# Regrouping the output products of an attention step on TensorE: block 3 with cross, block 0 with block 1

## The chip, the core and the metric

The kernel runs on one core of a Trainium2 chip. The metric is the device time of one execution in microseconds (us); lower is better. The time before is a median over three runs.

## The reference

A transformer layer on x of shape 8 x 512 x 256 with a context of 8 x 64 x 128. First attention (causal self-attention and cross-attention, 16 heads of 16 channels, softmax over keys), then a mixture of 64 experts of which each token takes 3.

```python
q, k, v = heads(xn @ Wq + bq), heads(xn @ Wk + bk), heads(xn @ Wv + bv)
y  = softmax(causal(q k^T) / 4) v                  # 512 x 512 scores per head
y += softmax(qc kc^T / 4) vc                       # 512 x 64 scores per head, keys from the context
x  = x + y @ Wp + bp
logits = layernorm(x) @ gate_w + gate_b            # top 3 of 64 experts, softmax over these 3
x  = x + sum over a token's experts of gate * (gelu(xn @ w1[e] + b1[e]) @ w2[e] + b2[e])
```

## The kernel before, in words

The program has three stages: `project` (projections, up to about 143 us), `attend` (attention, output projection and routing, to about 665 us) and `experts` (to the end). The change is in the TensorE program of `attend`, lines 840 to 1026.

**Steps.** `attend` works through 32 steps in order, one for each batch row and each group of G = 4 heads; everything is unrolled. It is a software pipeline: in step s, TensorE computes for step s the scores by query (`a`), for step s-2 the scores by key (`b`), for step s-3 the output products (`o`), and for steps s-7 to s-9 the routing of 128 tokens (`r[0]` to `r[2]`).

**Units.** A step has 13 units, k = 0 to 12. In each unit TensorE takes scores by query of unit k (L856, L859 and L867), whose maxima VectorE (DVE) takes from PSUM (L1117, L1130), and then scores by key of unit k (L901, and L894 for the cross keys in units 11 and 12), whose exponentials ScalarE (ACT) takes (L1048). Units 0 to 10 are self-attention, 11 and 12 cross. Both kinds of scores use two PSUM banks in turn. So unit k may start only when the maxima of unit k-2 are done:

```python
g = NA * (a.s - 1) + k                  # L844, NA = 13
wait(pe, a_max, g - 1)                  # L849: maxima of all units up to g-2
```

The same holds for scores by key and exponentials (L887).

**Output products.** For 4 heads at once, `outputs(a, j)` (L905) multiplies the exponentials of key block j by the values; the products of key block 0 have 512 columns, of block 1 384, of block 2 256 and of block 3 128. Each head's output has 32 partitions, so the four heads lie side by side in the array's columns. `cross_outputs` (L917) does the same for the cross keys with 512 columns. All accumulate in PSUM banks 6 and 7 and are counted by `o_done`. They are float32, and the profile shows two matmul records for each (x8 is 4 heads). GpSimd (POOL) masks the exponentials ahead of them (L776). After cross, ACT copies the sums (L1050), TensorE transposes them at unit 6 (L927), and VectorE divides by the denominators in its own unit 7, between the maxima of units 7 and 8 (L1144, L1148).

**VectorE's order.** VectorE's program (L1215) has the same 13 units: maxima of unit k, then small pieces of the routing or the division behind fixed units. Behind unit 9 it takes `bn_stats` (L1246) and the largest gate logits (L1165); behind unit 12 five small ones.

**Where the output products stood.** TensorE's `step` (L983) fixed the place of each: block 2 behind unit 0, block 3 behind unit 1, cross behind unit 2, block 0 of the next one behind unit 9 and block 1 behind unit 11.

Of the kernel before, what the change touches and what calls it, by code (L numbers as in the profile page):

```python
# [45 lines left out]
def wait(eng, sem, value):  # L46

    if not isinstance(value, int) or value > 0:
        eng.wait_ge(sem, value)
# [564 lines left out]
def attend(nc, blk, ps, ident, identb, qk, cks, vs, cvs, maskb, tri, loads, qk_in, v_in, c_in, route_in, parts_out, v_out,  # L614
# [15 lines left out]
    with ExitStack() as st:  # L630
# [57 lines left out]
        def block(j):  # L688
            return pt[:, G * OFF[j]:G * OFF[j] + G * WID[j]].rearrange("p (h n) -> p h n", h=G)
# [151 lines left out]
        def _(pe):  # L841
            def scores_by_query(a, k):

                g = NA * (a.s - 1) + k  # L844
                bank = A_BANK + g % 2
                if k == 0:
                    pe.wait_ge(qk_in[a.u], a.uses(4, 16 * QK_LOADS) + 16 * QK_LOADS)

                wait(pe, a_max, g - 1)  # L849
                if k < 11:  # L850
                    t = 0 if k < 1 else 1 if k < 3 else 2 if k < 7 else 3
                    first, count = ((0, 4), (0, 2), (2, 2), *((h, 1) for h in range(4)), *((h, 1) for h in range(4)))[k]
                    w = P * (t + 1)
                    for i in range(count):
                        h = first + i
                        mm = pe.matmul(ps[:, bank, i * w:(i + 1) * w], qk[0:KQ, a.u, Q, h, t * P:(t + 1) * P], qk[0:KQ, a.u, K, h, 0:w],  # L856
                                       start=True, stop=(t > 1))
                        if t < 2:
                            mm = pe.matmul(ps[:, bank, i * w + t * P:(i + 1) * w], identb[:], maskb[:], start=False, stop=True)  # L859
                else:  # L860
                    if k == 11:
                        pe.wait_ge(c_in[a.b % 2], 16 * C_LOADS * (a.b // 2 + 1))
                    for i in range(2):
                        t = 2 * (k - 11) + i
                        for h in range(G):
                            at = (i * G + h) * SC
                            mm = pe.matmul(ps[:, bank, at:at + SC], qk[0:KQ, a.u, CQ, h, t * P:(t + 1) * P],  # L867
                                           cks[0:KQ, a.b % 2, a.u * G + h, :], start=True, stop=True)
                mm.then_inc(a_psum, 1)

            def maxima_to_rows(a):
                pe.wait_ge(m_split, a.s)

                wait(pe, mT_ready, a.s - 1)
                if a.back(LAG - 1).exists:
                    pe.wait_ge(yT_ready, a.back(LAG - 1).s)
                if a.back(LAG + 1).exists:
                    pe.wait_ge(xnT_ready, a.back(LAG + 1).s)
                pe.transpose(ps[0:mT.shape[0], T_BANK, 0:P // 2].bitcast(BF16), mparts[:].rearrange("p i m -> p (i m)"), identb[:]
                             ).then_inc(mT_psum, 1)  # L880

            def scores_by_key(a, k):

                g = NB * (a.s - 1) + k
                bank = B_BANK + g % 2

                wait(pe, b_exp, g - 1)  # L887
                if k == 0:
                    pe.wait_ge(m_in[a.u % 2], a.uses(2, 16) + 16)
                if k >= FIRST[4]:  # L890
                    r = k - FIRST[4]
                    for i in range(2):
                        h = 2 * r + i
                        mm = pe.matmul(ps[i * SC:(i + 1) * SC, bank, :], cks[0:KM, a.b % 2, a.u * G + h, :], qk[0:KM, a.u, CQ, h, :],  # L894
                                       start=True, stop=True)
                else:
                    j = 0 if k < FIRST[1] else 1 if k < FIRST[2] else 2 if k < FIRST[3] else 3
                    count = (1, 1, 2, 4)[j]
                    for i in range(count):
                        h = (k - FIRST[j]) * count + i  # L900
                        mm = pe.matmul(ps[:, bank, i * WID[j]:(i + 1) * WID[j]], qk[0:KM, a.u, K, h, j * P:(j + 1) * P],  # L901
                                       qk[0:KM, a.u, Q, h, j * P:S], start=True, stop=True)
                mm.then_inc(b_psum, 1)

            def outputs(a, j):  # L905

                pe.wait_ge(masked, NT * (a.s - 1) + j + 1)
                if j == 0:

                    wait(pe, oT_read, a.s - 1)  # L910
                    pe.wait_ge(v_in[a.u], a.uses(4, 16) + 16)
                for h in range(G):
                    mm = pe.matmul(ps[h * HD:(h + 1) * HD, O_BANK, j * P:S], vs[:, a.u, j].rearrange("p o d g -> p (o d g)")[:, h::G],  # L913
                                   block(j)[:, h, :], start=(j == 0), stop=(j == NT - 1))
                mm.then_inc(o_done, 1)

            def cross_outputs(a):  # L917
                pe.wait_ge(b_exp, NB * a.s)

                wait(pe, oT_read, a.s - 1)  # L920
                for h in range(G):
                    mm = pe.matmul(ps[h * HD:(h + 1) * HD, O_BANK + 1, :],  # L922
                                   cvs[:, a.b % 2, h % 2, a.u].rearrange("p o d r -> p (o d r)")[:, h // 2::2], ptc[:, h // 2, :],
                                   start=True, stop=True)
                mm.then_inc(o_done, 1)
# [8 lines left out]
            def y_by_channel(r, m):  # L934

                pe.wait_ge(y_ready, U * (r.b + 1))
                wait(pe, mT_ready, min(m.s - 1, TOTAL))
                wait(pe, yT_ready, r.s - 1)
                wait(pe, xnT_ready, r.s - 2)
                for c in range(KC):  # L940
                    mm = pe.transpose(ps[:, T_BANK, c * P:(c + 1) * P], y_all[:, r.b % 2, r.u, c * P:(c + 1) * P], ident[:])
                mm.then_inc(yT_psum, 1)
# [34 lines left out]
            def places(r):  # L977
                pe.wait_ge(hot_ready, r.s)
                wait(pe, place_read, r.s - 1)
                pe.matmul(ps[:, R_BANK, 0:E], before[:], chosen[:, r.u, :], start=True, stop=False)  # L980
                pe.matmul(ps[:, R_BANK, 0:E], ones[:], sofar[:, r.u, :], start=False, stop=True).then_inc(place_psum, 1)

            def step(a):  # L983
                m, b, o = a.back(1), a.back(2), a.back(3)
                r = [a.back(LAG + k) for k in range(DEPTH)]
                for k in range(NA):
                    if a.exists:
                        scores_by_query(a, k)
                    if b.exists:
                        scores_by_key(b, k)  # L990
                    if k == 0 and o.exists:
                        outputs(o, 2)
                    if k == 1 and o.exists:
                        outputs(o, 3)
                    if k == 1 and a.s == TOTAL + 3:
                        biases_by_unit()
                    if k == 1 and r[0].exists:
                        y_by_channel(r[0], m)
                    if k == 1 and r[2].exists:
                        places(r[2])  # L1000
                    if k == 2 and o.exists:
                        cross_outputs(o)
                    if k == 3 and m.exists:
                        maxima_to_rows(m)
                    if k == 5 and r[0].exists:
                        projection(r[0])
                    if k == 6 and o.exists:
                        outputs_by_token(o)
                    if k == 7 and r[1].exists:
                        normal_by_channel(r[1], m)  # L1010
                    if k == 9 and r[1].exists:
                        gate_logits(r[1])
                    if k == 9 and b.exists:
                        outputs(b, 0)
                    if k == 11 and b.exists:
                        outputs(b, 1)

            def biases_by_unit():

                pe.wait_ge(b1_in, 16)  # L1020
                pe.wait_ge(b_exp, NB * TOTAL)
                for g in range(E * FC // P):
                    mm = pe.transpose(ps[:, B_BANK + 1, g * P:(g + 1) * P], b1_rows[:, g, :], ident[:])
                mm.then_inc(b1_psum, 1)

            unrolled(TOTAL, EXTRA, step)

        @blk.scalar
# [441 lines left out]
```

## Time and profile before

| | |
|---|---|
| time, median of 3 runs (lowest, highest) | 1137.4 us (1133.06, 1138.84) |
| the profiled execution's own time | 1138.47 us |
| its span, first to last instruction | 1136.7 us |
| TensorE busy | 1048.1 us (92%) |
| VectorE busy | 771.1 us (68%) |
| ScalarE busy | 729.4 us (64%) |
| GpSimd busy | 567.2 us (50%) |
| mean granted TensorE clock | 0.961 of full speed |

The profile is one execution. Starts are measured; the ends of matmuls are modelled, and matmuls overlap in the array, so the length of a matmul group is best read from its start to the start of what follows it. PE is TensorE's matmuls, PEld its weight loads, DVE is VectorE. "Idle before" and the name behind "<-" tell how long an engine stood still before an instruction and what ended that.

### The profile page before, as it was taken

How to read it: one execution, taken by the hardware profiler on the slowest of the kernel's cores; microseconds unless marked ns; L12 is line 12 of the kernel's file. 1: busy time of each engine (PE TensorE's matmuls, PEld its weight loads, DVE VectorE, ACT ScalarE, POOL GpSimd, SP SyncE). 2: the span in 40 equal slices, each digit the busy share in tenths (PEclk: the TensorE clock that was granted, in tenths of full speed). 3: DMA queues.
4: the chain of work that ended last, by engine and by line, in shares of the span. 5: the costliest groups of instructions: out<-in, count | busy, mean ns of one | idle time of the engine just before them, and what ended most of it. 6: DMA issues, size and time to landing. Idle time of an engine off the chain costs nothing.

```text
span 1136.7 us, 25331 instructions
## 1 busy us (share of the span) xinstructions
PE 1048.1 (92%) x8340; PEld 784.0 (69%) x8340; DVE 771.1 (68%) x1796; ACT 729.4 (64%) x1500; POOL 567.2 (50%) x674
## 2 busy tenths in 40 slices
PE   4888888899999999999998649999999999999996
PEld 3677634445555555555554339999999999999996
DVE  4777486668888888888875426666666666666663
ACT  3677525656666666666665238777777777777773
POOL 2577523325555555555556544433455554655452
PEclk9999969999999999999999559999999999999998
DMA  5678987788889888988849108999999999999992
GB/s 175 186 246 232 284 182 95 103 111 118 133 116 132 122 132 121 132 124 129 123 119 292 56 26 275 335 332 329 331 348 334 336 331 337 334 334 333 332 335 45
DMA packets 212639, 241.30 MB, mean 212 GB/s; under 512 B 53006, under 2 KB 187613, under 8 KB 212547
## 3 DMA queue, kind: packets, MB, share of 16 engines
q1 hardware_dynamic: 195810, 222.05, 76.4%
q0 software_dynamic: 15552, 17.30, 8.0%
q8 instruction: 45, 0.74, 0.3%
q10 hardware_dynamic: 1188, 0.85, 0.3%
q14 instruction: 44, 0.36, 0.1%
HBM read 197.70 MB, written 41.68 MB: 211 GB/s over the span
## 4 chain that ended last, share of the span: by engine, by line
PE 79%; DVE 5%; SPq 4%; issue 3%; DMA 3%; ACT 3%; POOL 2%; DVEq 0%; POOLq 0%; ACTq 0%
PE ps L1354 20%; PE ps L913 7%; PE ps L856 7%; PE ps L1369 6%; PE ps L1371 5%; PE ps L1370 5%; PE ps L901 5%; PE ps L954 3%; PE ps L922 3%; PE ps L931 2%; PE ps L410 2%; DVE masked_scores L1117 2%; PE ps L894 2%; PE ps L974 2%; PE ps L867 1%
## 5 line engine op out<-in xcount | busy, mean ns | idle before, releaser
L1048 ACT ACTIVATE pt<-ps 128x512 f32<-128x512 f32 (+1 forms) x352 | 194.1, 567 | 155.9 <-PE ps L901 155.1
L1320 POOL DMA_INDIRECT out_rows<-yg,tab x64 | 147.1, 2299 | 219.5 <-DMA out_rows<-yg,tab 189.7
L1354 PE MATMUL ps<-xgT,w_sb 128*128 128x128 f32 x2048 | 241.4, 277 | 0.0
L1354 PEld LDWEIGHTS ps<-xgT,w_sb 128*128 128x128 f32 x2048 | 236.0, 194 | 0.0
L1429 DVE TENSOR_TENSOR w_lo<-w_sb,w_hi 128x2048 fp32r<-128x2048 f32 x64 | 146.7, 2293 | 60.2 <-ACT w_hi L1394 60.2
L1394 ACT CAST w_hi<-w_sb 128x2048 fp32r<-128x2048 f32 x64 | 121.5, 1898 | 88.1 <-PE ps L1371 88.0
L1117 DVE CUSTOM_DVE_ANT_0 masked_scores<-ps,tri 128x384 bf16<-128x384 f32 (+1 forms) x256 | 153.5, 619 | 36.0 <-PE ps L856 34.2
L1399 ACT ACTIVATE hT<-ps,b1T 128x128 f32<-128x128 f32 x512 | 146.0, 368 | 25.3 <-PE ps L1354 21.4
L1369 PE MATMUL ps<-w_hi,h_hi 128*128 128x256 f32 x512 | 151.4, 296 | 0.0
L856 PE MATMUL ps<-qk 96*128 96x384 bf16 (+3 forms) x512 | 143.9, 314 | 6.5 <-DVE negm L1130 2.5
L1371 PE MATMUL ps<-w_hi,h_lo 128*128 128x256 f32 x512 | 144.6, 282 | 0.0
L1370 PE MATMUL ps<-w_lo,h_hi 128*128 128x256 f32 x512 | 144.6, 282 | 0.0
L776 POOL TENSOR_SCALAR_AFFINE_SELECT pt<-pt 128x512 f32<-128x512 f32 x128 | 83.1, 650 | 121.8 <-ACT pt L1048 121.5
L901 PE MATMUL ps<-qk 99*128 99x256 bf16 (+3 forms) x512 | 129.1, 303 | 5.6 <-ACT pt L1048 4.2
L1130 DVE TENSOR_REDUCE negm<-ps 128x8 f32<-128x512 f32 (+2 forms) x160 | 109.9, 688 | 29.8 <-PE ps L867 19.3
L803 POOL DMA_INDIRECT slot_table<-row,slot x96 | 97.1, 1011 | 60.0 <-DVE slot L1212 40.3
L1433 DVE TENSOR_TENSOR h_lo<-hT,h_hi 128x512 fp32r<-128x512 f32 x128 | 88.2, 689 | 55.9 <-ACT h_hi L1404 55.9
L856 PEld LDWEIGHTS ps<-qk 96*128 96x128 bf16 x512 | 49.8, 99 | 108.2 <-DVE negm L1117 52.8
L1369 PEld LDWEIGHTS ps<-w_hi,h_hi 128*128 128x128 f32 x512 | 97.6, 191 | 7.7
L913 PE MATMUL ps<-pt,vs 128*32 128x512 f32 (+3 forms) x1024 | 99.0, 459 | 2.4 <-POOL pt L776 2.3
L1370 PEld LDWEIGHTS ps<-w_lo,h_hi 128*128 128x128 f32 x512 | 97.9, 191 | 0.0
L1371 PEld LDWEIGHTS ps<-w_hi,h_lo 128*128 128x128 f32 x512 | 97.8, 191 | 0.0
(156 smaller groups left out, 1796.2 us busy)
## 6 DMA issues: line engine op xcount, KB each, us to landing
w_sb<-in_L_ffn_w SPq DMA_DIRECT2D x128, 1024.0 KB, 7.7
qk_parts<-parts SPq DMA_DIRECT2D x96, 192.0 KB, 4.3
qk<-qk_parts SPq DMA_DIRECT2D x32, 576.0 KB
qk<-qk_parts SPq DMA_DIRECT2D x96, 128.0 KB
qk<-qk_parts SPq DMA_DIRECT2D x96, 64.0 KB
x_sb<-in_x SPq DMA_DIRECT2D x8, 512.0 KB, 5.1
v_rows<-va SPq DMA_DIRECT2D x8, 512.0 KB, 4.7
vs<-v_rows SPq DMA_DIRECT2D x32, 128.0 KB, 7.9
```

The costliest lines, as they stand in the source:

```text
L856: mm = pe.matmul(ps[:, bank, i * w:(i + 1) * w], qk[0:KQ, a.u, Q, h, t * P:(t + 1) * P], qk[0:KQ, a.u, K, h, 0:w], start=True, stop=(t > 1))
L901: mm = pe.matmul(ps[:, bank, i * WID[j]:(i + 1) * WID[j]], qk[0:KM, a.u, K, h, j * P:(j + 1) * P], qk[0:KM, a.u, Q, h, j * P:S], start=Tru ...
L913: mm = pe.matmul(ps[h * HD:(h + 1) * HD, O_BANK, j * P:S], vs[:, a.u, j].rearrange("p o d g -> p (o d g)")[:, h::G], block(j)[:, h, :], st ...
L1048: act.activation(dst, src, ACT.Exp).then_inc(b_exp, 1)
L1117: dve.tensor_tensor_reduce(out=masked_scores[:, k % 3, 0:w], in0=ps[:, bank, 0:w], in1=tri[:, S - w:S], scale=-1.0, scalar=-LOW, op0=ALU.a ...
L1320: pool.indirect_dma_start(out=out, out_offset=bass.IndirectOffsetOnAxis(ap=tab[:, a.s - 1, 0:1].bitcast(U32), axis=0), in_=yg[:, a.u], in_ ...
L1354: mm = pe.matmul(ps[:, 2 + 2 * (a.u % 2) + n // 4, (n % 4) * P:(n % 4 + 1) * P], w1_sb[:, a.u, c, n * P:(n + 1) * P], xgT[:, a.u % 2, c, : ...
L1369: pe.matmul(bank, h_hi[:, par, n, :], w2_hi[:, par, n, :], start=False, stop=False)
L1370: pe.matmul(bank, h_hi[:, par, n, :], w2_lo[:, par, n, :], start=False, stop=False)
L1371: mm = pe.matmul(bank, h_lo[:, par, n, :], w2_hi[:, par, n, :], start=False, stop=(n == FC - 1))
L1399: act.activation(hT[:, a.u % 2, n, :], ps[:, 2 + 2 * (a.u % 2) + n // 4, (n % 4) * P:(n % 4 + 1) * P], ACT.Gelu, bias=b1T[:, bass.ds((a.b ...
L1429: dve.tensor_tensor(w2_lo[:, par], w2_sb[:, a.u], w2_hi[:, par].bitcast(F32), ALU.subtract).then_inc(w2_split, 1)
```

## The change

Block 3 no longer has a place of its own behind unit 1; it goes behind unit 2, directly ahead of cross. Block 0 (behind unit 9) and block 1 (behind unit 11) both go behind unit 12, one directly after the other, so they are the last thing TensorE does in a step. The order in which the output products follow each other is the same as before. Nothing is added or removed, and the programs of the other engines are the same.

```diff
                     if k == 0 and o.exists:
                         outputs(o, 2)
-                    if k == 1 and o.exists:
-                        outputs(o, 3)
                     if k == 1 and a.s == TOTAL + 3:
                         biases_by_unit()
...
                     if k == 2 and o.exists:
+                        outputs(o, 3)
                         cross_outputs(o)
...
-                    if k == 9 and b.exists:
+                    if k == 12 and b.exists:
                         outputs(b, 0)
-                    if k == 11 and b.exists:
                         outputs(b, 1)
```

On TensorE, from the gate logits of unit 9 to the first scores of the next step. L913 is an output product, L856 and L867 are scores by query, L901 and L894 scores by key. Before:

```order
L974 MATMUL ps<-gw_sb,xnT 128x64 x2
L913 MATMUL ps<-pt,vs 32x512 x4
L856 MATMUL ps<-qk 128x512
L901 MATMUL ps<-qk 128x128 x4
L867 MATMUL ps<-cks,qk 128x64 x8
L894 MATMUL ps<-qk,cks 64x512 x2
L913 MATMUL ps<-pt,vs 32x384 x4
L867 MATMUL ps<-cks,qk 128x64 x8
L894 MATMUL ps<-qk,cks 64x512 x2
L856 MATMUL ps<-qk 128x128
```

The same place after the change:

```order
L974 MATMUL ps<-gw_sb,xnT 128x64 x2
L856 MATMUL ps<-qk 128x512
L901 MATMUL ps<-qk 128x128 x4
L867 MATMUL ps<-cks,qk 128x64 x8
L894 MATMUL ps<-qk,cks 64x512 x2
L867 MATMUL ps<-cks,qk 128x64 x8
L894 MATMUL ps<-qk,cks 64x512 x2
L913 MATMUL ps<-pt,vs 32x512 x4
L913 MATMUL ps<-pt,vs 32x384 x4
L856 MATMUL ps<-qk 128x128
```

The 512-column and the 384-column product went from ahead of units 10 and 12 to behind unit 12; units 10, 11 and 12 now follow each other with no output product between them.

On TensorE, from unit 1's last scores by key to unit 3 (L859 adds the causal mask, L941 transposes y, L980 and L981 are places of the routing, L922 is cross). Before:

```order
L901 MATMUL ps<-qk 128x512
L913 MATMUL ps<-pt,vs 32x128 x4
L941 MATMUL ps<-ident,y_all 128x128 x2
L980 MATMUL ps<-chosen,before 128x64
L981 MATMUL ps<-sofar,ones 128x64
L856 MATMUL ps<-qk 128x256
L859 MATMUL ps<-maskb,identb 128x128
L856 MATMUL ps<-qk 128x256
L859 MATMUL ps<-maskb,identb 128x128
L901 MATMUL ps<-qk 128x512
L922 MATMUL ps<-ptc,cvs 32x512 x4
L856 MATMUL ps<-qk 128x384
```

The same place after the change:

```order
L901 MATMUL ps<-qk 128x512
L941 MATMUL ps<-ident,y_all 128x128 x2
L980 MATMUL ps<-chosen,before 128x64
L981 MATMUL ps<-sofar,ones 128x64
L856 MATMUL ps<-qk 128x256
L859 MATMUL ps<-maskb,identb 128x128
L856 MATMUL ps<-qk 128x256
L859 MATMUL ps<-maskb,identb 128x128
L901 MATMUL ps<-qk 128x512
L913 MATMUL ps<-pt,vs 32x128 x4
L922 MATMUL ps<-ptc,cvs 32x512 x4
L856 MATMUL ps<-qk 128x384
```

The 128-column product went from behind unit 1 to directly ahead of cross.

## Rows read from the trace of the kernel before

**Rows 1.** The page, part 1: busy time, share of the span, instructions.

```profile
PE 1048.1 (92%) x8340; PEld 784.0 (69%) x8340; DVE 771.1 (68%) x1796; ACT 729.4 (64%) x1500; POOL 567.2 (50%) x674
```

**Rows 2.** Busy time by stretch: PE, PEld, DVE, ACT, POOL, clock, DMA share, GB/s.

```profile
300.00:450.00 150.00, 149.44 (x1317) 80.23 (x1318) 128.01 (x415) 94.89 (x209) 82.28 (x147) 1.00 0.85 125
```

**Rows 3.** The chain that ended last, around units 3 and 5: start, us, what.

```profile
377.89 0.28 PE ps L856
...
378.20 0.56 DVE masked_scores L1117
...
378.82 0.34 PE ps L856
```

**Rows 4.** Timeline of PE, unit 9 to the next step: start, length, instruction, idle before.

```profile
411.65 0.39 PE L856 MATMUL ps<-qk 96*128 96x512 bf16 x1
...
412.91 1.09 PE L913 MATMUL ps<-pt,vs 128*32 128x512 f32 x8
413.94 0.39 PE L856 MATMUL ps<-qk 96*128 96x512 bf16 x1
414.17 0.39 PE L901 MATMUL ps<-qk 99*128 99x128 bf16 x4
...
415.06 0.88 PE L913 MATMUL ps<-pt,vs 128*32 128x384 f32 x8
415.87 0.41 PE L867 MATMUL ps<-cks,qk 96*128 96x64 bf16 x8
416.21 0.41 PE L894 MATMUL ps<-qk,cks 99*64 99x512 bf16 x2
416.55 0.23 PE L856 MATMUL ps<-qk 96*128 96x128 bf16 x1
```

**Rows 5.** Timeline of DVE in the same stretch, maxima of units 7, 8, 10, 12.

```profile
410.90 0.69 DVE L1117 CUSTOM_DVE_ANT_0 masked_scores<-ps,tri 128x512 bf16<-128x512 f32 x1 [0.36 <-PE ps L856]
...
411.94 0.69 DVE L1148 TENSOR_TENSOR y<-ps,recip 128x512 f32<-128x512 f32 x1
412.55 0.68 DVE L1117 CUSTOM_DVE_ANT_0 masked_scores<-ps,tri 128x512 bf16<-128x512 f32 x1
...
414.11 0.21 DVE L1165 MAX8 top<-ps 128x8 f32<-128x64 f32 x1
414.37 0.69 DVE L1117 CUSTOM_DVE_ANT_0 masked_scores<-ps,tri 128x512 bf16<-128x512 f32 x1
...
416.31 0.69 DVE L1130 TENSOR_REDUCE negm<-ps 128x8 f32<-128x512 f32 x1 [0.64 <-PE ps L867]
```

**Rows 6.** Timeline of PE, units 1 to 3: block 3 and cross in their old places.

```profile
403.90 0.38 PE L901 MATMUL ps<-qk 99*128 99x512 bf16 x1
404.21 0.45 PE L913 MATMUL ps<-pt,vs 128*32 128x128 f32 x8
404.60 0.44 PE L941 MATMUL ps<-ident,y_all 128*128 128x128 f32 x2
...
405.58 1.07 PE L922 MATMUL ps<-ptc,cvs 128*32 128x512 f32 x8
406.58 0.34 PE L856 MATMUL ps<-qk 96*128 96x384 bf16 x1
```

**Rows 7.** The chain again, blocks 2 and 3: apart, and in step 35 together.

```profile
601.42 0.60 PE ps L913 x8
...
602.34 0.39 PE ps L913 x8
...
612.72 0.82 PE ps L913 x16
```

**Rows 8.** Timeline of DVE in step 5: maxima of unit 10.

```profile
198.76 0.69 DVE L1117 CUSTOM_DVE_ANT_0 masked_scores<-ps,tri 128x512 bf16<-128x512 f32 x1 [0.34 <-PE ps L856]
```

**Rows 9.** Timeline of PE in step 5: scores of unit 12.

```profile
200.26 0.41 PE L867 MATMUL ps<-cks,qk 96*128 96x64 bf16 x8
```

**Rows 10.** Timeline of PE: the first scores of step 9 and of step 32.

```profile
243.64 0.23 PE L856 MATMUL ps<-qk 96*128 96x128 bf16 x1
...
574.72 0.23 PE L856 MATMUL ps<-qk 96*128 96x128 bf16 x1
```

## The prediction

> **What bounds the kernel now.** I read the page first, for the engines' shares; then the busy times of a stretch, for the stage that the change touches; then the chain that ended last, to see who releases TensorE; and then the timelines of TensorE and VectorE side by side through one step. By the page TensorE is the busiest engine, 92% of the span [rows 1], and in the attention stage it is busy for 149.44 of 150 us at full granted clock, VectorE for 128.01 [rows 2]. Read alone, this says that whatever shortens TensorE's program shortens the kernel. The chain says more: between units 3 and 5 of a step it leaves TensorE, passes through a piece of VectorE, the maxima of unit 3, and comes back [rows 3]. The busy time hides this, because the modelled lengths of matmuls overlap: 0.39 us stands for scores that take 0.23 from start to start, 413.94 to 414.17 [rows 4].
>
> So I look at the end of a step, where the change takes two products out. VectorE waits for unit 7's scores and starts their maxima at 410.90 [rows 5], done at 410.90 + 0.69 = 411.59. TensorE's unit 9, which needs them, starts at 411.65 [rows 4]: 0.06 later, a hand-over and no more. TensorE is therefore already held at unit 9. From 410.90 VectorE is busy without a wait that the timeline shows: maxima of 7, reciprocals and division, maxima of 8, of 9, statistics, largest logits, maxima of 10 at 414.37 to 415.06, then those of 11; only before those of 12 does it wait again, 0.64 us [rows 5]. TensorE in the same stretch has two output products, block 0 from 412.91 to 413.94 (1.03) and block 1 from 415.06 to 415.87 (0.81) [rows 4]. **They fill the time in which VectorE works through its long run.** Unit 12 needs the maxima of unit 10, done at 415.06, and starts at 415.87: the slack is 0.81 us, where 1.84 us of products stand ahead of it. Behind unit 12 it is the other way round: VectorE waits for TensorE.
>
> The steps are alike: step 9 begins at 243.64 and step 32 at 574.72 [rows 10], 331.08 us over 23 periods, 14.39 each; I take the step from 402.17 to 416.55 for all 24 (9 to 32). Their period is a loop through both engines: unit 0 to unit 7 on TensorE, VectorE's run from 7 to 10, unit 12 and back to unit 0 on TensorE.
>
> **The change, part by part, for one of these steps.**
>
> *Blocks 0 and 1 leave units 9 and 11.* TensorE could reach unit 12 by 1.84 us sooner, but unit 8's maxima (done at 412.55 + 0.68 = 413.23 [rows 5]) now hold unit 10, unit 9's hold unit 11, and unit 10's hold unit 12 until 415.06 + 0.06 = 415.12. It gains 415.87 - 415.12 = **0.75**, not 1.84; the rest becomes three short waits. VectorE can hardly hurry: the largest logits end at 414.11 + 0.21 = 414.32 and unit 10's maxima start at 414.37 [rows 5], so at best 0.05 to 0.07 more.
>
> *Both go behind unit 12*, where nothing covers them: next is unit 0 of the next step, whose scores VectorE waits for. The pair's price lies between that of the two apart, 1.84, and what stands for such a pair in step 35: there blocks 2 and 3 happen to stand together and take 0.82, where apart they take 0.60 + 0.39 = 0.99 [rows 7]. Adjacency saves 0.17, and I take 1.84 - 0.17 = **1.67**, since it is the same pair of instructions with more columns. The matmuls that switch to it now come from unit 12's cross scores; 416.21 to 416.55 before a full-width matmul [rows 4] shows 0.34, and I leave that as it is.
>
> The Trainium skill (TensorE: Matmul & The Clock Gate, Part 3, "What overlaps and what doesn't") says that a weight load overlaps a running matmul only when its row group differs. All output products use all 128 rows, so by that rule the second product would hide none of its loads and the sum would go towards the 1.84 end. The 0.82 of step 35 [rows 7] speaks against it.
>
> *Block 3 goes from unit 1 to cross.* In unit 1, 403.90 to 404.60 is scores by key, block 3 and the switch into it, 0.70 [rows 6]; without block 3 the 512 columns of scores take the 0.23 of [rows 4], a gain of 0.47. Ahead of cross, which takes 405.58 to 406.58 = 1.00 [rows 6], it comes back as 0.39 - 0.17 = 0.22. Net **-0.25** by unit 3, and it counts in full, since VectorE waits for unit 3's scores on the chain [rows 3]. Bounds: without the saving of adjacency -0.08, and -0.27 at best.
>
> *What else hangs on it.* The waits of the moved products are met: masks and values are ready earlier than before, as each product stands later or as late, and the order in which blocks are released is unchanged. ACT's next exponentials of block 0 come behind the first scores by key of the next step, which TensorE issues after the pair anyway. No DMA and no queue of SP or POOL has an instruction moved. Cost 0.
>
> Sum for a step: -0.75 + 1.67 - 0.25 = **+0.67**; by 24 steps **+16.1**.
>
> *Steps 3 to 8* have no logits and no statistics behind unit 9, and VectorE idles 0.34 before unit 10's maxima at 198.76 [rows 8]. These end at 199.45, unit 12 starts at 200.26 [rows 9], slack 0.81 again; with the 0.34 given up, TensorE gains 0.81 - 0.06 + 0.34 = 1.09. Then -1.09 + 1.67 - 0.25 = +0.33, by 6 steps **+2.0**.
>
> *Steps 33 and 34* have no scores by query, so no maxima hold them; the pair only trades places with unit 12. I take 0; at worst the 1.67 of each is uncovered, +3.3.
>
> Together **+18.1**. The profiled execution took 1138.47, its span 1136.7, and 1.8 lies around it, untouched. That execution is 1.1 above the median of 1137.4, so on the median's scale the forecast is 1137.4 + 18.1 = **1155.5 us**, slower.
>
> **The rivals.**
>
> *TensorE alone decides, and the kernel gets faster.* Each step loses two islands of narrow matmuls between wide ones, worth 0.17 (pair) and 0.25 (block 3): 0.42 by 30 steps = 12.6, **1124.8**. It holds if VectorE's maxima of unit 10 came ready at least 1.09 us earlier (1.84 less the 0.75), so that unit 12 could follow at once. For it: 149.44 of 150 us busy [rows 2]. Against: the 0.06 before unit 9, VectorE's run without a wait [rows 4, 5]. Chance 0.08.
>
> The Trainium skill (TensorEngine Tiling, "Tiling Modes", key properties) says that a change of tiling mode drains the engine, and that rule alone would make this change a gain. The 0.17 of [rows 7] agrees with it as far as TensorE's own time goes.
>
> *No saving from adjacency.* The pair costs 1.84 and the block 3 move gives 0.08: (-0.75 + 1.84 - 0.08) x 24 + (-1.09 + 1.84 - 0.08) x 6 = 24.2 + 4.0, **1165.6**. Against: [rows 7]. Chance 0.08.
>
> *VectorE runs faster once no product runs beside it.* If its 4.16 us from 410.90 to 415.06 shrank by 0.6, the step would come out even, **1139**. Against: its maxima of 512 columns take 0.68 at 412.55, with block 0 running beside them, and 0.69 at 410.90 without [rows 5]. Chance 0.06.
>
> **How the numbers follow.** The forecast has 0.78. Its own bounds: at the low end 0.07 more of VectorE's run, -0.27 for block 3, and 1.65 for the pair give +0.56 by 24 and +0.22 by 6, +15, 1152; at the high end the second rival and part of the tail, 1167. The range of 8 in 10 is 1149 to 1166: it holds the forecast and the second rival and leaves out the other two, and a little below for slack that I did not see. A measurement of this kernel can tell about 0.5%, 5.7 us, from no change. Faster 0.08, same 0.06, slower 0.86.
>
> **What would show it.** Right: a period near 15.05 in steps 9 to 32; TensorE waiting for VectorE ahead of units 10, 11 and 12, with unit 12 starting 0.06 behind unit 10's maxima; the pair at 1.67 from its start to unit 0; VectorE waiting for unit 0 where it did not; cross and block 3 together at 1.22. Wrong: a period under 14.4, or unit 12 starting well behind unit 10's maxima (TensorE alone decides), a pair of 1.84 (no saving), or maxima that got shorter. If the period is right and the total is not, steps 33 and 34 are the place to look.

## The result and the profile after

The changed kernel is slower: 1167.38 us median of 4 runs (1164.34 to 1174.47) against 1138.12 for the kernel before in the same comparison, ratio 1.0263, 95% interval 1.0228 to 1.0297. The forecast of 1155.5 us had the sign and not the size: the time lies above its range of 1149 to 1166. Ratios go by fast executions alone, but three traces below (both waits filled, unit 10's wait filled, VectorE relieved) are of slow ones, whose extra time lies after step 32 begins: 587 to 620 us to the end, against 560 to 568 in the others. In the profile after, lines of VectorE stand two lower than before (L1115 is the L1117 of before); in the other kernels they shift by one or two as well.

The page's part 1 and its row of granted clock, after:

```profile
PE 1058.6 (91%) x8340; PEld 788.0 (68%) x8340; DVE 768.6 (66%) x1796; ACT 730.8 (63%) x1500; POOL 576.6 (50%) x674
...
PEclk9999979999999998999989659999999999999998
```

Little has changed by shares [rows 1]. The stage shows more. Busy time by stretch, after: the one that answers to [rows 2], then one step without and one with what is told below.

```profile
300.00:450.00 150.00, 143.73 (x1207) 76.45 (x1200) 116.33 (x381) 88.01 (x193) 74.39 (x132) 0.95 0.77 118
```
```profile
316.71:331.58 14.87, 14.18 (x130) 7.86 (x126) 12.20 (x40) 9.16 (x20) 7.95 (x14) 1.00 0.74 123
...
537.51:553.85 16.34, 15.65 (x130) 7.99 (x126) 12.15 (x40) 9.16 (x20) 7.81 (x15) 0.91 0.70 109
```

Both TensorE and VectorE are busy for less of the 150 us than in [rows 2], and the granted clock there is 0.95 where it was 1.00. There are two kinds of step: 14.87 us at full clock and 16.34 at a mean clock of 0.91. TensorE and VectorE towards the end of the first of these steps, as timelines (325.15 is VectorE's start on unit 7, 328.50 on unit 10):

```profile
326.58 0.66 PE L974 MATMUL ps<-gw_sb,xnT 128*128 128x64 f32 x4
327.55 0.39 PE L856 MATMUL ps<-qk 96*128 96x512 bf16 x1 [0.31 <-DVE negm L1115]
...
329.23 0.41 PE L867 MATMUL ps<-cks,qk 96*128 96x64 bf16 x8 [0.32 <-DVE negm L1115]
329.57 0.41 PE L894 MATMUL ps<-qk,cks 99*64 99x512 bf16 x2
329.90 1.74 PE L913 MATMUL ps<-pt,vs 128*32 128x512 f32 x16
331.58 0.23 PE L856 MATMUL ps<-qk 96*128 96x128 bf16 x1
```
```profile
325.15 0.69 DVE L1115 CUSTOM_DVE_ANT_0 masked_scores<-ps,tri 128x512 bf16<-128x512 f32 x1 [0.36 <-PE ps L856]
...
328.36 0.21 DVE L1163 MAX8 top<-ps 128x8 f32<-128x64 f32 x1
328.50 0.67 DVE L1115 CUSTOM_DVE_ANT_0 masked_scores<-ps,tri 128x512 bf16<-128x512 f32 x1
...
332.25 0.69 DVE L1128 TENSOR_REDUCE negm<-ps 128x4 f32<-128x512 f32 x1 [1.09 <-PE ps L859]
```

TensorE now waits for VectorE's maxima ahead of units 10 and 12. Unit 10's maxima end at 328.50 + 0.67 = 329.17 and unit 12 starts at 329.23, a hand-over of 0.06 where 0.81 of slack stood [rows 4, 5]. The pair takes 329.90 to 331.58 = 1.68. VectorE waits 1.09 for unit 0; before, unit 12 was the one it waited for [rows 5]. So far this is what was forecast. Block 3 directly ahead of cross, in the same step:

```profile
319.59 0.46 PE L913 MATMUL ps<-pt,vs 128*32 128x128 f32 x8
319.87 1.04 PE L922 MATMUL ps<-ptc,cvs 128*32 128x512 f32 x8
320.84 0.34 PE L856 MATMUL ps<-qk 96*128 96x384 bf16 x1
```

The two take 1.25; unit 0 to unit 3 is 316.71 to 320.84 = 4.13, where it was 402.17 to 406.58 = 4.41.

What was not forecast is the other kind of step. The end of step 30, TensorE's timeline and the busy time of that stretch:

```profile
581.40 0.52 PE L867 MATMUL ps<-cks,qk 96*128 96x64 bf16 x8 [0.33 <-DVE negm L1115]
581.85 0.64 PE L894 MATMUL ps<-qk,cks 99*64 99x512 bf16 x2
582.41 2.95 PE L913 MATMUL ps<-pt,vs 128*32 128x512 f32 x16
585.30 0.23 PE L856 MATMUL ps<-qk 96*128 96x128 bf16 x1
```
```profile
581.60:585.00 3.40, 3.40 (x26) 0.89 (x21) 1.74 (x7) 0.71 (x2) 1.79 (x7) 0.51 0.34 82
```

The same pair takes 582.41 to 585.30 = 2.89: the granted clock is 0.51 there, the lower of its two levels, 1.2 GHz. There are 12 such stretches of 3.4 us in steps 9 to 32, each beginning around unit 12, behind the waits, and running over the pair, and one more in step 8 (the expectations below count 13 for both together). They are called half-speed stretches here. The kernel before has none in these steps. Nor are they a matter of the one traced execution: the mean granted clock was 0.939 to 0.949 in all four executions of the changed kernel, and 0.958 to 0.966 in every execution of the kernel before in the comparisons below.

### The profile page after: what moved, and what is told of

It reads as the page before. It is cut to its first block, busy times and chain, and to the rows that moved or that the text cites. A ratio compares the mean times of both kernels' runs of the same rounds, so it can differ in the third digit from the quotient of the medians.

```text
span 1162.6 us, 25331 instructions
## 1 busy us (share of the span) xinstructions
PE 1058.6 (91%) x8340; PEld 788.0 (68%) x8340; DVE 768.6 (66%) x1796; ACT 730.8 (63%) x1500; POOL 576.6 (50%) x674
## 4 chain that ended last, share of the span: by engine, by line
PE 36%; DMA 35%; DVE 14%; issue 8%; ACT 4%; POOL 2%; POOLq 1%; DVEq 0%; SPq 0%; ACTq 0%
DMA out_rows<-yg,tab 33%; PE ps L913 9%; DVE masked_scores L1115 8%; PE ps L856 5%; PE ps L901 3%; PE ps L954 3%; PE ps L410 3%; PE ps L931 2%; PE ps L922 2%; PE ps L867 1%; PE ps L859 1%; PE ps L894 1%; POOL parts L330 1%; DVE y L1146 1%; ACT xn_sb L458 1%
## 5 line engine op out<-in xcount | busy, mean ns | idle before, releaser
L1318 POOL DMA_INDIRECT out_rows<-yg,tab x64 | 155.1, 2424 | 208.4 <-DMA out_rows<-yg,tab 183.5
L1115 DVE CUSTOM_DVE_ANT_0 masked_scores<-ps,tri 128x384 bf16<-128x384 f32 (+1 forms) x256 | 152.5, 617 | 40.3 <-PE ps L856 39.8
L856 PE MATMUL ps<-qk 96*128 96x384 bf16 (+3 forms) x512 | 143.8, 313 | 19.7 <-DVE negm L1115 14.5
L901 PE MATMUL ps<-qk 99*128 99x256 bf16 (+3 forms) x512 | 128.6, 302 | 4.4 <-ACT pt L1046 4.2
L856 PEld LDWEIGHTS ps<-qk 96*128 96x128 bf16 x512 | 50.4, 100 | 118.5 <-DVE negm L1115 45.8
L913 PE MATMUL ps<-pt,vs 128*32 128x512 f32 (+3 forms) x1024 | 108.9, 527 | 0.0
```

Of the source, the lines that this page charges most:

```text
L1115: dve.tensor_tensor_reduce(out=masked_scores[:, k % 3, 0:w], in0=ps[:, bank, 0:w], in1=tri[:, S - w:S], scale=-1.0, scalar=-LOW, op0=ALU.a ...
L1318: pool.indirect_dma_start(out=out, out_offset=bass.IndirectOffsetOnAxis(ap=tab[:, a.s - 1, 0:1].bitcast(U32), axis=0), in_=yg[:, a.u], in_ ...
```

## The experiments

The question was where the 12 us beyond the forecast came from. Theory A: TensorE's clock falls because it stands still between unit 9 and the pair. Theory B: it falls because of the pair itself, a long run of narrow matmuls. Theory C, taken up later: it takes the standstill and the pair behind it. Periods below are those of steps 12 to 31, read from the first scores of a step to those of the next.

**Block 3 alone.**

```diff
-                    if k == 1 and o.exists:
-                        outputs(o, 3)
...
                     if k == 2 and o.exists:
+                        outputs(o, 3)
                         cross_outputs(o)
```

> Only block 3 goes next to cross; blocks 0 and 1 stay behind units 9 and 11. Nothing here makes TensorE wait longer for VectorE, so all theories that blame the pair expect a gain: unit 0 to unit 3 took 4.41 us before and 4.13 in the changed kernel (316.71 to 320.84), 0.28 less, by 30 steps -8.4 us, ratio near 0.993, period 14.1, and the granted clock of steps 9 to 32 stays full. If grouping by itself lowers the clock, some steps show a half-speed stretch and the ratio is 1 or more.

Measured: ratio 1.0048 (1.0025 to 1.0070), no half-speed stretch in steps 9 to 32, but a period of 14.57, longer than before: a miss. Steps 4 to 7, which have no places yet, went from 13.64 to 13.40, 0.24 less where 0.28 was expected. TensorE's timeline of this kernel, unit 1, shows why:

```profile
402.69 0.38 PE L901 MATMUL ps<-qk 99*128 99x512 bf16 x1
402.90 0.38 PE L941 MATMUL ps<-ident,y_all 128*128 128x128 f32 x2
403.59 0.20 PE L980 MATMUL ps<-chosen,before 128*128 128x64 bf16 x1 [0.31 <-DVE sofar L1184]
```

The routing's places (L980) need VectorE's choice behind unit 0, and wait for it where block 3 used to stand: they start 403.59 - 402.90 = 0.69 behind the transposes of y (L941), against 318.88 - 318.66 = 0.22 in the changed kernel. These 0.47 less the 0.28 gained are the 0.19 by which the period grew. Block 3 was cover for VectorE too. In the changed kernel this wait doesn't appear, since VectorE is idle ahead of unit 0 there and reaches its choice earlier in the step.

**Blocks 0 and 1 alone.**

```diff
-                    if k == 9 and b.exists:
+                    if k == 12 and b.exists:
                         outputs(b, 0)
-                    if k == 11 and b.exists:
                         outputs(b, 1)
```

> Only blocks 0 and 1 go behind unit 12; block 3 stays behind unit 1. If the pair is what costs and the two moves add up, the result is the changed kernel's +2.6% plus the 0.7% that block 3 gave back: ratio 1.033, period of an undisturbed step 14.87 + 0.28 = 15.15, and again some ten half-speed stretches behind unit 12, each worth 1.5 us. If the two moves together are needed for the half-speed stretches, the clock stays full and the ratio is 1.02 or less.

Measured: ratio 1.0362 (1.0328 to 1.0396), 15.15 for an undisturbed step, 12 half-speed stretches in steps 9 to 32. Moving blocks 0 and 1 is what costs, and it does so without the move of block 3.

**The waits filled.** The changed kernel, with matmuls whose results are overwritten, in both waits:

```diff
+    FILL = {10: (512, 512), 12: (512, 256)}
...
+            def filler(a, o, columns):
+                pe.wait_ge(oT_read, o.s)
+                for w in columns:
+                    pe.matmul(ps[:, O_BANK + 1, 0:w], qk[0:KQ, a.u, Q, 0, 0:P], qk[0:KQ, a.u, K, 0, 0:w], start=True, stop=True)
...
                 for k in range(NA):
+                    if k in FILL and a.exists and o.exists:
+                        filler(a, o, FILL[k])
                     if a.exists:
                         scores_by_query(a, k)
```

> The changed kernel with matmuls of no use (results are overwritten) in the time in which TensorE waits ahead of unit 10 (two of 512 columns, 0.43 us) and of unit 12 (512 and 256 columns, 0.32 us). The pair stays where it is. Theory A, the clock falls because TensorE stands still ahead of units 10 to 12: the half-speed stretches of steps 9 to 32 go (13 in the changed kernel, about 1.5 us each), all periods are near 14.9, ratio near 1.010. Theory B, the clock falls because of the pair itself, 1.7 us of narrow matmuls: the stretches stay and the ratio is 1.026 or, with the extra matmuls, more.

Measured: no half-speed stretch in steps 9 to 32, steps 12 to 31 all 14.87, ratio 1.0153 (1.0099 to 1.0206). The order of everything that counts is that of the changed kernel, and so is the pair; only the standstill is gone, and with it the stretches. Theory B falls: the pair alone does not lower the clock. The ratio is above the 1.010 expected; steps 9 to 32 account for 1.010 (11.1 us), steps 3 to 8 for another 2.2 us, and the rest stays open.

**One wait filled.** The same with `FILL = {10: (512, 512)}` and with `FILL = {12: (512, 256)}`.

> The changed kernel with the matmuls of no use ahead of unit 10 alone (two of 512 columns); the standstill of about 0.4 us ahead of unit 12 stays. Theory A (the clock falls because TensorE stands still between unit 9 and the pair): fewer half-speed stretches than the changed kernel's 13 in steps 9 to 32, perhaps none, ratio between 1.010 and 1.025. If only the standstill right ahead of the pair counts, all 13 stay and the ratio is 1.026.

Measured: no stretch, 14.87, ratio 1.0064 (1.0029 to 1.0099).

> The same with the matmuls of no use ahead of unit 12 alone; the standstill of about 0.5 us ahead of unit 10 stays. Theory A: again fewer than 13 stretches, ratio 1.010 to 1.025. If only the standstill right ahead of the pair counts, none stays and the ratio is 1.010.

Measured: no stretch in steps 9 to 32, 14.87, ratio 1.0150 (1.0090 to 1.0210). Busy time by stretch of the first and of the second of these two:

```profile
300.00:450.00 150.00, 146.22 (x1291) 79.98 (x1283) 122.29 (x401) 91.59 (x200) 80.14 (x144) 1.00 0.79 122
```
```profile
300.00:450.00 150.00, 146.32 (x1281) 80.33 (x1279) 123.33 (x404) 92.84 (x204) 80.40 (x142) 1.00 0.79 123
```

Either filling is enough; neither wait lowers the clock alone. From step 9's first scores to step 32's these kernels take 342.2 us (240.92 to 583.14 in the first), the changed kernel 361.1 (240.49 to 601.64), the kernel before 331.1 [rows 10]. That splits the change's cost in the steady steps: 11.1 us for the order itself, 18.9 for the clock, 1.6 for each of the 12 stretches. The two ratios lie apart although these steps are alike: steps 3 to 8 take 81.96 us in the first and 84.63 in the second, and what else parts them is open.

**The pair inside VectorE's run.** Block 3 as in the change, blocks 0 and 1 together behind unit 9:

```diff
                     if k == 9 and b.exists:
                         outputs(b, 0)
-                    if k == 11 and b.exists:
                         outputs(b, 1)
```

> Block 3 next to cross as in the change, but blocks 0 and 1 together behind unit 9, inside VectorE's long run, so nothing is taken from ahead of unit 10. Theory A (waits): the clock stays full, unit 12 comes 0.17 earlier than before and unit 3 0.28, -0.45 by 24 steps and about as much in the six before: -11 to -13 us, ratio 0.989 to 0.991. Theory B (the pair itself): half-speed stretches appear behind unit 9 as they did behind unit 12, ratio 1.00 to 1.01.

Measured: ratio 1.0034 (1.0011 to 1.0058), no stretch in steps 9 to 32, period 14.57. The pair stands there, TensorE has no wait ahead of units 10 to 12 that the trace shows, and the clock stays, as theory A has it. The gain did not come, neither at unit 3 nor at unit 12. VectorE's timeline in this kernel, unit 10, and the wait of TensorE for the places (us in 150, times, longest):

```profile
415.17 0.69 DVE L1115 CUSTOM_DVE_ANT_0 masked_scores<-ps,tri 128x512 bf16<-128x512 f32 x1 [0.79 <-PE ps L856]
```
```profile
PE ps L980 <- DVE sofar L1183: 3.3, 10, 0.5
```

The pair is too long for the place: VectorE runs out of work and stands still 0.79 until unit 10's scores, which now come behind both products, and unit 12 follows these maxima by 0.07 (415.93). From unit 3 to unit 12 it is 415.93 - 406.64 = 9.29, as before (415.87 - 406.58). The places wait as in the first experiment, and unit 3 comes 0.19 later and not 0.28 earlier.

**VectorE relieved.** The changed kernel, with two pieces of VectorE moved from behind unit 9 to behind unit 11:

```diff
-                    if k == 9 and r[0].exists:
+                    if k == 11 and r[0].exists:
                         between()
                         dve.bn_stats(stats[:], x1[:, (r[0].s - 1) % 3])
-                    if k == 9 and r[1].exists:
+                    if k == 11 and r[1].exists:
                         largest(r[1])
-                between()
+                dve.drain()
```

> The changed kernel, but VectorE takes the statistics and the largest logits behind unit 11 and not behind unit 9, so that the maxima of unit 10 follow those of unit 9 at once (0.47 sooner); a drain is added behind unit 12. If VectorE's run is what holds unit 12, unit 12 comes 0.41 sooner and an undisturbed step takes 14.46 and not 14.87; the standstill ahead of unit 12 goes and with it, by theory A, part of the half-speed stretches: ratio 1.001 if all go, 1.018 if none. If something else sets the period it stays at 14.87.

Measured: period 14.47 against 14.46 expected, no stretch in steps 9 to 32, ratio 1.0034 (1.0005 to 1.0063). Making unit 10's maxima earlier makes the step shorter by as much, so VectorE's run is what held unit 12, and with less standing still the clock stays, the pair being where it was.

**VectorE burdened.** The kernel before, with work that nobody reads in VectorE's run:

```diff
+        scratch = sb("scratch", [P, 3, S], F32)
...
+                    if k == 9 and a.exists and b.exists:
+                        for i in range(3):
+                            dve.tensor_tensor(scratch[:, i], tri[:], tri[:], ALU.add)
```

> The kernel before, with three additions of 128x512 that nobody reads put on VectorE ahead of unit 10's maxima, about 1.8 us; TensorE's order is untouched, so there is no pair of output products. Unit 12's slack of 0.81 is used up and TensorE stands still for about 1.0 us ahead of unit 12: period 14.38 + 1.05 = 15.4. Theory A (standstill alone lowers the clock): half-speed stretches appear in steps 9 to 32, as in the changed kernel, ratio above 1.035. Theory C (it takes the standstill and the pair behind it): the clock stays full, ratio near 1.027.

The additions took 2.98 us and not 1.8, so TensorE's wait is twice what I had meant. Its timeline and the busy time of the whole step:

```profile
543.36 0.88 PE L914 MATMUL ps<-pt,vs 128*32 128x384 f32 x8
546.26 0.61 PE L868 MATMUL ps<-cks,qk 96*128 96x64 bf16 x8 [2.02 <-DVE negm L1118]
```
```profile
529.06:547.37 18.31, 16.24 (x128) 8.29 (x126) 15.50 (x44) 9.15 (x20) 8.42 (x14) 0.88 0.67 96
```

Measured: ratio 1.0851 (1.0753 to 1.0949) and 18 half-speed stretches in steps 9 to 32, some of 6.8 us, with no pair behind unit 12 and TensorE's order that of the kernel before. A standstill of this length is enough to lower the clock, and theory C, as worded, falls. That one of the changed kernel's size would do it without the pair was not tried, so a share of the pair in its stretches is not ruled out.

**A cover for the places.** Block 3 next to cross as in the first experiment, and the places one unit later:

```diff
-                    if k == 1 and r[2].exists:
+                    if k == 2 and r[2].exists:
                         places(r[2])
                     if k == 2 and o.exists:
+                        outputs(o, 3)
                         cross_outputs(o)
```

> The first experiment (block 3 next to cross, blocks 0 and 1 as before) took 14.57 a step and not 14.1, and its trace shows TensorE waiting for the routing's places (L980, fed by VectorE's choice behind unit 0) at the spot where block 3 had stood. Here the places go behind unit 2, ahead of block 3 and cross, so that unit 2's scores fill the wait. If block 3 had covered that wait, as blocks 0 and 1 cover unit 10's to 12's, the step now takes 14.38 - 0.28 = 14.1, the clock stays full and the ratio is 0.992 to 0.995, faster than both kernels. If grouping block 3 with cross costs something by itself, the step stays at 14.5 or more and the ratio at 1.00 or above.

Measured: ratio 0.9912 (0.9879 to 0.9945), 1129.54 us median, period 14.10, no stretch. Its busy time by stretch:

```profile
300.00:450.00 150.00, 149.45 (x1329) 84.79 (x1328) 131.16 (x426) 97.09 (x213) 85.97 (x148) 1.00 0.88 127
```

TensorE is as busy as in [rows 2], with more instructions in the same time. This is the only version here that beats both kernels, by 0.9% against the kernel before: it takes the gain of grouping where nothing stands uncovered.

**All versions side by side.** The time that TensorE stands still in a usual step between 12 and 31, gaps of its timeline added up, against the half-speed stretches in steps 9 to 32: 0.06 us in the kernel before, with both waits filled and in the last experiment, no stretch; 0.36 to 0.38 with block 3 alone, the pair inside VectorE's run, either wait filled and VectorE relieved, no stretch; 0.69 in the changed kernel and with blocks 0 and 1 alone, 12 each; 2.07 with VectorE burdened, 18. The pair stands behind unit 12 in four of the kernels without a stretch, and the one with 18 has none.

## Why the forecast had the sign and missed the size

- *Who bounds the step.* Right. Blocks 0 and 1 were cover for VectorE's run; without them unit 12 follows unit 10's maxima by 0.06. Relieving VectorE shortened the step by the amount forecast.
- *TensorE alone decides*, the first rival: refuted by the same hand-over. *VectorE runs faster*, the third: from unit 7's to the end of unit 10's maxima it takes 329.17 - 325.15 = 4.02 where it took 4.16, 0.14 less and not 0.6.
- *The pair's price.* 1.67 forecast, 1.68 measured, where the two apart take 1.84; the second rival, no saving from adjacency, falls too. The Trainium skill's rule that a weight load overlaps a running matmul only when its row group differs (TensorE: Matmul & The Clock Gate, Part 3, "What overlaps and what doesn't") does not agree with these 1.68, nor with the 0.82 of [rows 7].
- *Block 3.* -0.25 forecast, 4.13 - 4.41 = -0.28 measured in the changed kernel. The argument had a gap all the same: it asked whether VectorE waits for unit 3 and not who stands behind block 3 in TensorE's own order. Alone, the move costs 14.57 - 14.38 = 0.19 a step.
- *The gain at unit 12*, a term that was mis-sized: 0.75 forecast, with 0.05 to 0.07 more as its best bound; 0.90 measured, as unit 3 to unit 12 takes 329.23 - 320.84 = 8.39 where it took 415.87 - 406.58 = 9.29. VectorE starts unit 10's maxima 0.14 behind the largest logits' start (328.36 to 328.50) where it took 0.26 before [rows 5], because their scores are there in time. The bound had counted from the logits' end, but the next instruction starts before that end. With block 3's 0.03 more, the step comes to +0.49 and not +0.67, or 11.1 us over 23 periods where the forecast had 15.4.
- *"The rest becomes three short waits"*, the step that failed. I gave these waits no price beyond their length. They let TensorE's granted clock fall in half of the steps: 18.9 us over the same periods, more than the 11.1 that all other terms come to together. Every duration of the sum was taken at a clock of 1.00 [rows 2], and no rival asked whether that would hold. Filling the waits brings the clock back, the pair elsewhere leaves it alone, and a longer standstill without the pair lowers it more often. This miss and the one before it pull opposite ways: without the 18.9 us the median would have been near 1148.5 (an estimate, 1167.38 - 18.9), and with unit 10's wait filled 1148.56 was measured, just below the range. That the time lies only 1.4 above the range is partly luck.
- *Steps 3 to 8.* +2.0 forecast; 157.00 to 240.49 after against 162.19 to 243.64 before is +2.0. The agreement is partly chance, as it holds one half-speed stretch in step 8; steps 4 to 7 are 13.95 against 13.64, +0.31 where +0.33 was forecast. In these two executions the stage ahead begins step 3 some 5 us sooner after than before, which the change does not touch; so the spans of these two differ by 25.9, less than the medians, 29.3.
- *Steps 33 and 34.* Taken as 0. From step 33's first scores to what follows cross in step 35 it was 589.10 to 615.34 before and is 616.66 to 642.19 after, 26.2 and 25.5: nothing was lost there.

The Trainium skill (TensorE: Matmul & The Clock Gate, "A second HAM failure mode: psum-queue depth-cycling") describes a kernel in which TensorE pauses briefly between groups of matmuls, often enough that the clock swings between its two levels. The 12 stretches here, behind waits of 0.31 and 0.32 us, agree with that.

## What to carry to other kernels

Work that looks misplaced in the program of the busiest engine may be standing in a wait; before moving it, look at what the next instruction needs and when that is ready, and move it only where something else fills the hole, as the places did in the last experiment. When a forecast opens waits in TensorE's program, the clock it has been granted is one of the quantities that can change: price the sum at both levels. A cheap test for it is to fill the waits with matmuls of no use.

## What the runs showed of the hardware that was not expected

- The granted clock fell to half without any long pause: in the changed kernel the waits that the trace shows before units 10 and 12 are 0.31 and 0.32 us, with TensorE working between them. Filling either left the clock at full speed through all of steps 9 to 32.
- It does not happen in every step. Steps come in a repeating pattern, from step 18 on two disturbed and one not (16.41, 16.35, 15.01).
- An addition of two float32 tiles of 128x512 in VectorE took 0.99 us from start to start (542.54 to 545.52 for three).
